# A cross-attention and FFN kernel: buffers per sample under way instead of per round, noise loaded into the state, one matmul per bias, another order of steps

**Profiler page.** One profiled execution on the slowest core, in us unless ns is written; L12 is line 12 of the kernel. 1 busy time (PEld: TensorE's weight loads), 2 busy tenths in 40 slices (PEclk: granted clock), 3 DMA queues, 4 the chain that ended last, 5 costly groups with the idle time before them and its releaser, 6 DMA issues.

```text
span 1277.4 us, 36778 instructions
## 1 busy us (share of the span) xinstructions
PE 1123.1 (88%) x15529; PEld 897.4 (70%) x15529; DVE 1027.4 (80%) x2044; ACT 691.8 (54%) x1434; POOL 479.9 (38%) x475
## 2 busy tenths in 40 slices
PE   6975769898999999999999999999999999988654
PEld 2554748696868787878777787878696968675532
DVE  3779786868798989898898989797979797667454
ACT  1444766363747475655656565757474747343332
POOL 1222042535353535344443536262626353313110
PEclk9988879999999999999999999999999999999876
DMA  8344620211110202020202010101010110100000
GB/s 278 109 143 172 210 88 17 92 42 41 44 46 8 81 2 74 15 74 15 73 15 68 21 61 28 62 27 61 27 61 28 55 47 2 34 2 21 14 13 8
DMA packets 33422, 72.81 MB, mean 57 GB/s; under 512 B 2301, under 2 KB 2325, under 8 KB 32106
## 3 DMA queue, kind: packets, MB, share of 16 engines
q1 hardware_dynamic: 32704, 70.36, 16.5%
q10 hardware_dynamic: 554, 0.09, 0.0%
HBM read 67.13 MB, written 3.31 MB: 55 GB/s over the span
## 4 chain that ended last, share of the span: by engine, by line
PE 55%; DVE 28%; issue 6%; ACT 4%; POOL 3%; DMA 3%; ACTq 0%; DVEq 0%; SPq 0%; POOLq 0%
PE psum L612 9%; PE psum L749 8%; PE psum L604 6%; DVE st L850 6%; PE psum L725 6%; PE psum L812 4%; PE psum L820 4%; PE psum L734 4%; PE psum L762 4%; DVE state L863 4%; DVE state L1054 2%; DVE hat L856 2%; POOL st L1265 2%; DVE quant L1133 2%; PE psum L621 2%
## 5 line engine op out<-in xcount | busy, mean ns | idle before, releaser
L1265 POOL TENSOR_TENSOR st<-st,const 100x1 f32<-100x1 f32 x176 | 118.7, 677 | 205.4 <-DVE st L853 205.0
L1268 POOL TENSOR_TENSOR xbig<-xtmp,xbig 128x512 f16<-128x512 f32 (+1 forms) x96 | 131.0, 1372 | 91.2 <-ACT xbig L1230 91.2
L1289 POOL TENSOR_TENSOR e<-e,st 128x600 f32<-128x600 f32 x48 | 58.0, 1208 | 281.7 <-DVE st L1022 281.7
L612 PE MATMUL psum<-w_w,S 128*100 128x512 f16 x576 | 136.4, 383 | 20.9 <-ACT S L1226 19.8
L1201 ACT ACTIVATE S<-psum 128x400 f16<-128x400 f32 x96 | 48.4, 504 | 190.6 <-PE psum L621 188.8
L612 PE MATMUL psum<-w_M,S 128*100 128x512 f16 x576 | 133.9, 382 | 2.1 <-DVE w_w L922 2.1
L1210 ACT ACTIVATE e<-psum,st,const 128x100 f32<-128x100 f32 x288 | 121.0, 435 | 6.3 <-DVE st L1016 5.2
L604 PE MATMUL psum<-S,w_A 128*128 128x100 f16 x2304 | 115.9, 207 | 8.0 <-ACT S L1201 4.4
L725 PE MATMUL psum<-S,xbig 128*128 128x100 f16 x2304 | 115.0, 211 | 8.7 <-ACT S L1204 6.1
L604 PE MATMUL psum<-S,w_w 128*128 128x100 f16 x2304 | 119.0, 210 | 3.2 <-DVE w_w L922 1.7
L604 PEld LDWEIGHTS psum<-S,w_w 128*128 128x128 f16 x2304 | 111.7, 99 | 12.8 <-issue 5.7
(11 more groups left out here) (161 smaller groups left out, 2438.1 us busy)
## 6 DMA issues: line engine op xcount, KB each, us to landing
xbig<-in_ctx SPq DMA_DIRECT2D x16, 1280.0 KB
cond<-cond_b SPq DMA_DIRECT2D x48, 200.0 KB
hbuf<-in_L_ffn_w SPq DMA_DIRECT2D x8, 1024.0 KB, 5.0
row_fb<-in_L_ffn_w SPq DMA_DIRECT2D x8, 1024.0 KB, 5.1
noise_x<-in_x SPq DMA_DIRECT2D x16, 200.0 KB
ffx<-in_x SPq DMA_DIRECT2D x16, 200.0 KB
out_x<-ffx SPq DMA_DIRECT2D x16, 200.0 KB
xbig<-in_ctx SPq DMA_DIRECT2D x16, 164.0 KB
```

The costliest lines, as they stand in the source:

```text
L612: mm = pe.matmul(bank[0:K, :], s[:, c, :], W[w][:, a, c, :], start=(first and c == 0 and a == 0), stop=(not first and c == C - 1))
L1265: pool.tensor_tensor(dst[0:n, :], var, col(MHALF, n), ALU.pow).then_inc(sm[kind], 1)
L1268: return pool.tensor_tensor(dst, src, hi, ALU.subtract)
L1289: pool.tensor_tensor(x[:, :, :], x[:, :, :], rinv[l].unsqueeze(2).to_broadcast([P, NT, K]), ALU.mult).then_inc(sm[kind], 1)
```

**Timings so far.**

| | us |
|---|---|
| time (median of 3 runs) | 1275.55 (1275.17 to 1275.85) |
| time of the profiled execution | 1279.3 |
| its span | 1277.4 |
| PE busy | 1123.1 (88%) |
| PE weight loads busy | 897.4 (70%) |
| DVE busy | 1027.4 (80%) |
| ACT busy | 691.8 (54%) |
| POOL busy | 479.9 (38%) |

**Reference program.**

```python
B, N, K, D, T = 16, 722, 100, 512, 3          # samples, context rows, slots, width, rounds
# x: (16, 100, 512), cond_1024: (16, 512), ctx_1024: (16, 722, 512)
noise = _layernorm(x)
x_in = _ln(ctx_1024, lnkv_g, lnkv_b);  k = x_in @ wk + bk;  v = x_in @ wv + bv
slots = q_mu + jnp.exp(q_logsig) * noise
for _ in range(T):
    prev = slots
    q = _ln(slots, lnq_g, lnq_b) @ wq + bq
    attn = jax.nn.softmax(jnp.einsum('bnd,bkd->bnk', k, q) / D ** -0.5, axis=-1) + 1e-8
    attn = attn / jnp.sum(attn, axis=1, keepdims=True)
    upd = jnp.einsum('bnk,bnd->bkd', attn, v)
    slots = upd @ wu + bu + prev
    h = _ln(slots, lnm_g, lnm_b) @ w1 + b1
    slots = jax.nn.gelu(h, approximate=False) @ w2 + b2 + slots
    slots = _ln(slots + x_cls[:, None, :], lnp_g, lnp_b)       # x_cls is cond_1024
x = x + slots
# FFN: layernorm, 8-bit activations and ternary weights (512 -> 2048 -> 512), gelu between
h = qlinear(layernorm(_layernorm(x), gamma, beta), w1, b1)
return x + qlinear(jax.nn.gelu(h, approximate=False), w2, b2)
```

**Modification.**

- There are three lanes; sample b works in lane b % 3. `state`, `S`, `F`, `phi`, `plo`, `rcol` and the statistics are indexed by the lane, not by the round, and there are three states, not four. `beta` writes the state in place.
- The waits that kept sample b off a buffer of sample b - 1 in the same round go (`tq_hi` on `W2b`, `s1a` and `beta` on `beta` or `f_x1`).
- x is loaded as noise into the lane's state, with a semaphore for each lane, once `f_x1` of sample b - 3 has read it; `noise_x` goes.
- The five bias rows lie in five partitions of one tile, and a selector of five rows picks one of them in a matmul over five rows.
- The three lists of steps are new. The FFN's lag is 4 slots at most, where it was 5.

```diff
-    ("T_q", 0, 1), ("x_lo", 3, 1), ("sq2", 2, 3), ("f_s2", 0, 5), ("x_hat", 4, 1), ("tq_hi", 0, 1), ("r_q", 2, 3),
...
+    ("c_load", 2, 3), ("Lb", 1, 2), ("rc2", 2, 3), ("f1o", 3, 4), ("x_lo", 5, 1), ("pm", 2, 3), ("f_g", 2, 4),
+    ("tq_hi", 0, 1), ("f_g", 3, 4), ("x_out", 4, 1), ("f_m", 0, 4), ("phi", 2, 3), ("q", 0, 1), ("tq_lo", 0, 1),
+    ("f_bi", 0, 4), ("qb", 0, 1), ("smax1", 1, 2), ("smax2", 1, 2), ("plo", 2, 3), ("f_g", 1, 4), ("x_T", 5, 1),
+    ("q_hi", 0, 1), ("U", 2, 3), ("Ub", 2, 3), ("f_m", 1, 4), ("f_m", 2, 4), ("q_lo", 0, 1), ("f_m", 3, 4),
+    ("f_sa", 0, 4), ("f_sb", 0, 4), ("f_sc", 0, 4), ("x_out", 5, 1), ("un1", 2, 3), ("exp", 1, 2), ("L", 0, 1),
+    ("rc1", 1, 2), ("un2", 2, 3), ("f_rn", 0, 4), ("rc2", 1, 2), ("f_q2", 0, 4), ("Lb", 0, 1), ("f_rn", 2, 4),
+    ("u_hi", 2, 3), ("f_T2", 0, 4), ("f_rn", 1, 4), ("pm", 1, 2), ("WU", 2, 3), ("f_T2o", 0, 4), ("f_q2", 1, 4),
+    ("phi", 1, 2), ("smax1", 0, 1), ("f_T2", 1, 4), ("smax2", 0, 1), ("u_lo", 2, 3), ("f_T2o", 1, 4), ("WUb", 2, 3),
+    ("f_rn", 3, 4), ("f_q2", 2, 4), ("s1a", 2, 3), ("plo", 1, 2), ("c_load", 1, 2), ("x_load", 0, 0), ("f_T2", 2, 4),
+    ("f_q2", 3, 4), ("U", 1, 2), ("f_T2o", 2, 4), ("s1b", 2, 3), ("s1c", 2, 3), ("f_T2", 3, 4), ("x_bn", 0, 0),
+    ("x_bn", 1, 0), ("x_bn", 2, 0), ("exp", 0, 1), ("Ub", 1, 2), ("rc1", 0, 1), ("un1", 1, 2), ("f_T2o", 3, 4),
+    ("un2", 1, 2), ("f2", 0, 4), ("r_m", 2, 3), ("hat_m", 2, 3), ("cond", 2, 3), ("u_hi", 1, 2), ("T_m", 2, 3),
+    ("WU", 1, 2), ("rc2", 0, 1), ("u_lo", 1, 2), ("WUb", 1, 2), ("x_bn", 3, 0), ("tm_hi", 2, 3), ("x_ag", 0, 0),
+    ("f_out", 0, 4), ("x_bn", 4, 0), ("tm_lo", 2, 3), ("x_bn", 5, 0), ("pm", 0, 1), ("x_ag", 1, 0), ("W1", 2, 3),
+    ("W1b", 2, 3), ("s1a", 1, 2), ("phi", 0, 1), ("U", 0, 1), ("x_r", 0, 0), ("gelu", 2, 3), ("x_hat", 0, 0),
+    ("s1b", 1, 2), ("s1c", 1, 2), ("plo", 0, 1), ("r_m", 1, 2), ("x_hat", 1, 0), ("Ub", 0, 1), ("h_hi2", 2, 3),
+    ("x_hi", 0, 0), ("hat_m", 1, 2), ("g_lo", 2, 3), ("T_m", 1, 2), ("x_hi", 1, 0), ("x_lo", 0, 0), ("tm_hi", 1, 2),
+    ("un1", 0, 1), ("W2", 2, 3), ("un2", 0, 1), ("x_lo", 1, 0), ("x_hat", 2, 0), ("cond", 1, 2), ("W2b", 2, 3),
+    ("f_load", 0, 3), ("tm_lo", 1, 2), ("t1", 2, 3), ("x_hat", 3, 0), ("x_hi", 2, 0), ("t2", 2, 3), ("t3", 2, 3),
+    ("u_hi", 0, 1), ("lnp", 2, 3), ("W1", 1, 2), ("u_lo", 0, 1), ("c_load", 0, 1), ("W1b", 1, 2), ("r_p", 2, 3),
+    ("WU", 0, 1), ("beta", 2, 3), ("gelu", 1, 2), ("h_hi2", 1, 2), ("WUb", 0, 1), ("g_lo", 1, 2), ("W2", 1, 2),
+    ("s1a", 0, 1), ("store", 0, 4), ("s1b", 0, 1), ("W2b", 1, 2), ("s1c", 0, 1), ("f_x1", 0, 3), ("r_m", 0, 1),
+    ("f_s1", 0, 3), ("hat_m", 0, 1), ("n_load", 0, 0), ("t1", 1, 2), ("t2", 1, 2), ("x_T", 0, 0), ("f_s2", 0, 3),
+    ("t3", 1, 2), ("lnp", 1, 2), ("cond", 0, 1), ("T_m", 0, 1), ("tm_hi", 0, 1), ("tm_lo", 0, 1), ("x_out", 0, 0),
+    ("W1", 0, 1), ("r_p", 1, 2), ("beta", 1, 2), ("W1b", 0, 1), ("f_r", 0, 3), ("gelu", 0, 1), ("sq1", 2, 2),
+    ("x_T", 1, 0), ("sq2", 2, 2), ("f_hat", 0, 3), ("r_q", 2, 2), ("h_hi2", 0, 1), ("g_lo", 0, 1), ("W2", 0, 1),
+    ("hat_q", 2, 2), ("T_q", 2, 2), ("x_out", 1, 0), ("f_be", 0, 3), ("W2b", 0, 1), ("tq_hi", 2, 2), ("x_hi", 3, 0),
+    ("f_q1", 0, 3), ("q", 2, 2), ("tq_lo", 2, 2), ("f_qa", 0, 3), ("x_lo", 2, 0), ("t1", 0, 1), ("f_qb", 0, 3),
+    ("t2", 0, 1), ("qb", 2, 2), ("x_T", 2, 0), ("x_lo", 3, 0), ("f_qc", 0, 3), ("q_hi", 2, 2), ("t3", 0, 1),
+    ("lnp", 0, 1), ("q_lo", 2, 2), ("x_out", 2, 0), ("r_p", 0, 1), ("f_qd", 0, 3), ("beta", 0, 1), ("L", 2, 2),
+    ("f_T", 0, 3), ("Lb", 2, 2), ("f_To", 0, 3), ("sq1", 1, 1), ("sq2", 1, 1), ("x_T", 3, 0), ("x_hat", 4, 0),
+    ("n_bn", 0, 0), ("r_q", 1, 1), ("hat_q", 1, 1), ("x_hi", 4, 0), ("f1", 0, 3), ("smax1", 2, 2), ("smax2", 2, 2),
+    ("x_lo", 4, 0), ("T_q", 1, 1), ("x_out", 3, 0), ("f1o", 0, 3), ("n_ag", 0, 0), ("f1", 1, 3), ("f1o", 1, 3),
+    ("tq_hi", 1, 1), ("x_T", 4, 0), ("n_hat", 0, 0), ("tq_lo", 1, 1), ("exp", 2, 2), ("n_r", 0, 0), ("f1", 2, 3),
+    ("f1o", 2, 3), ("n_beta", 0, 0), ("x_hat", 5, 0), ("q", 1, 1), ("qb", 1, 1), ("f1", 3, 3), ("sq1", 0, 0),
+    ("sq2", 0, 0), ("q_hi", 1, 1), ("r_q", 0, 0), ("L", 1, 1), ("rc1", 2, 2), ("hat_q", 0, 0), ("f_g", 0, 3),
+    ("T_q", 0, 0), ("x_hi", 5, 0), ("q_lo", 1, 1),
...
 LAST_STEPS = [
...
+    ("smax1", 2, 15), ("c_load", 2, 15), ("f1", 0, 14), ("smax2", 2, 15), ("f1o", 0, 14), ("exp", 2, 15),
+    ("f1", 1, 14), ("f1o", 1, 14), ("rc1", 2, 15), ("rc2", 2, 15), ("f1", 2, 14), ("pm", 2, 15), ("f_g", 0, 14),
+    ("f1", 3, 14), ("phi", 2, 15), ("f1o", 2, 14), ("plo", 2, 15), ("f_g", 1, 14), ("f_m", 0, 14), ("U", 2, 15),
+    ("f_bi", 0, 14), ("f_g", 2, 14), ("f1o", 3, 14), ("f_m", 1, 14), ("Ub", 2, 15), ("f_m", 2, 14), ("f_g", 3, 14),
+    ("f_m", 3, 14), ("un1", 2, 15), ("f_sa", 0, 14), ("un2", 2, 15), ("f_sb", 0, 14), ("u_hi", 2, 15),
+    ("u_lo", 2, 15), ("f_sc", 0, 14), ("WU", 2, 15), ("f_rn", 0, 14), ("f_rn", 1, 14), ("f_q2", 0, 14),
+    ("WUb", 2, 15), ("s1a", 2, 15), ("f_T2", 0, 14), ("f_rn", 3, 14), ("f_rn", 2, 14), ("f_q2", 1, 14),
+    ("s1b", 2, 15), ("f_T2o", 0, 14), ("f_T2", 1, 14), ("s1c", 2, 15), ("f_T2o", 1, 14), ("f_q2", 2, 14),
+    ("r_m", 2, 15), ("hat_m", 2, 15), ("f_T2", 2, 14), ("f_q2", 3, 14), ("T_m", 2, 15), ("f_T2o", 2, 14),
...
     row = {n: sb("row_" + n, [P, D]) for n in ROWS}
     fb1 = sb("row_fb1", [P, H])
     xtmp = [sb(f"xtmp{i}", [P, D]) for i in range(2)]
-    noise_x = sb("noise_x", [P, D])
     ffx = sb("ffx", [P, 2, D])
     ffn_x, f_hat = ffx[:, 0, :], ffx[:, 1, :]
-    state = [sb(f"state{j}", [P, D]) for j in range(ROUNDS + 1)]
+
+    state = [sb(f"state{j}", [P, D]) for j in range(LANES)]
     cond = [sb(f"cond{i}", [P, D]) for i in range(2)]
-    S = [sb(f"S{l}", [P, 2, C, K], F16) for l in range(ROUNDS)]
-    F = [sb(f"F{l}", [P, C, K]) for l in range(ROUNDS)]
+    S = [sb(f"S{l}", [P, 2, C, K], F16) for l in range(LANES)]
+    F = [sb(f"F{l}", [P, C, K]) for l in range(LANES)]
     e_bufs = [sb(f"e{i}", [P, NT, K]) for i in range(2)]
-    phi = [sb(f"phi{l}", [P, NT, K], F16) for l in range(ROUNDS)]
-    plo = [sb(f"plo{l}", [P, NT, K], BF16) for l in range(ROUNDS)]
-    rcol = [sb(f"rcol{l}", [P, K]) for l in range(ROUNDS)]
+    phi = [sb(f"phi{l}", [P, NT, K], F16) for l in range(LANES)]
+    plo = [sb(f"plo{l}", [P, NT, K], BF16) for l in range(LANES)]
+    rcol = [sb(f"rcol{l}", [P, K]) for l in range(LANES)]
     hat = [sb(f"hat{i}", [P, D]) for i in range(2)]
     hbuf = sb("hbuf", [P, H])
     quant = sb("quant", [P, D], BF16)
...
     E = spare1[:, 0:3 * C * P].rearrange("p (v c k) -> p v c k", v=3, c=C)
     M_raw = spare1.rearrange("p (c d) -> p c d", c=C)
     last_row = {n: spare2[:, i * D:(i + 1) * D] for i, n in enumerate(NORMED)}
-    bias_row = {"q": state[0][0:1, :], "k": state[1][0:1, :], "v": state[2][0:1, :], "1": state[3][0:1, :],
-                "u": ffx[0:1, 0, :]}
+
+    BIASES = ("q", "k", "v", "1", "u")
+    NBIAS = len(BIASES)
     vecs = hbuf[0:NV, 0:P]
-    e_last = hbuf[0:1, 2 * P:3 * P]
+    biases = hbuf[0:NBIAS, D:2 * D]
+    e_last = fb1[0:NBIAS, 0:NBIAS * P].rearrange("p (n k) -> p n k", n=NBIAS)
     cond2 = hbuf[0:B, 2 * D:3 * D]
     b2_row = hbuf[0:B, 3 * D:4 * D]
     vT = rcol[0][:, 0:NV]
...
             elif kind == "n_load":
-                after(sp, "s1a", 0, b - 1)
-                sp.dma_start(noise_x[0:K, :], ins["x"][b]).then_inc(sm["noise_in"], 16)
+                after(sp, "f_x1", 0, b - LANES)
+                sp.dma_start(state[lane][0:K, :], ins["x"][b]).then_inc(sm[f"noise_in{lane}"], 16)
...
-                    pe.wait_ge(sm["bias_in"], 16 * 5)
-                    pe.matmul(bank, e_last, bias_row[n], start=False, stop=True).then_inc(sm["h_br"], 1)
+                    pe.wait_ge(sm["bias_in"], 16 * NBIAS)
+                    pe.matmul(bank, e_last[:, BIASES.index(n), :], biases, start=False, stop=True).then_inc(sm["h_br"], 1)
...
         link(dve.memset(e_last, 0.0))
-        dve.memset(e_last[:, P - 1:P], 1.0).then_inc(sm["e_last_set"], 1)
+        dve.wait_ge(sm["ident"], 1)
+        dve.tensor_copy(e_last[:, :, P - 1], idf[0:NBIAS, 0:NBIAS]).then_inc(sm["e_last_set"], 1)
...
             elif kind == "sq1":
                 if l == 0:
                     after(dve, "n_beta", 0, b)
                 else:
                     after(dve, "beta", l - 1, b)
-                stats(("sq", l), (noise_x if l == 0 else state[l])[0:K, :], kind)
+                stats(("sq", lane), state[lane][0:K, :], kind)
...
             elif kind == "s1a":
                 after(dve, "WUb", l, b)
-                if l == 0:
-                    after(dve, "beta", 0, b - 1)
-                dve.scalar_tensor_tensor(out=state[l][0:K, :], in0=proj[buffer("proj", "WU", l, b)][0:K, :], scalar=col(IM, K),
-                                         in1=(noise_x if l == 0 else state[l])[0:K, :], op0=ALU.mult, op1=ALU.add
```

(76 more changed lines are left out.)

400 lines of the change are left out of this document (165 added, 235 removed), and 41 rows, old and new, of tables (FIRST_STEPS, LAST_STEPS, SLOT_LAG).

**Effect.** Run time went down by 3.5%.

The kernel after the change takes 1231.57 us (1230.84 to 1232.99) against 1275.7 us (1275.17 to 1277.41) for the kernel before: a ratio of 0.9653, 95% interval 0.9636 to 0.967, or 44 us less. The forecast was 1250 us, range 1220 to 1282.

A forecast was written before the change was run, and what follows sets the result against it. TensorE was taken to bound the kernel between about 300 and 1100 us, with only its idle time to save. 1275.5 less 12 (steady part), 6 (head) and 7 (tail) gives 1250.5 us; predicted 1250, range 1220 to 1282.

The forecast's parts named there:

- That TensorE bounds the steady part: Between about 300 and 1100 us TensorE is the limit, busy 95.8 of the 100 us from 600 to 700.
- the change can only save its idle time: Whole kernel: only TensorE idle time can go: about 50 us in first 200, 2.8 per period, 36 in last 77.
- Steady part: In the steady periods, a third of TensorE's idle time goes: 1 us a period, 12 us in all.
- Head: In the first 200 us, three samples start round 0 side by side, noise loaded early: 6 of 50 idle us saved.
- Tail: In the last 77 us, the last FFN starts earlier, part given back as work moved forward: 7 us saved.
- The way to the other side: Steady period: close WU, T_m, W1, W2 each wait 0.7 to 1.0 us; period grows about 2 us; slower, chance 0.19.
- The bias matmuls with five rows cost the same: In the head, the five bias matmuls over five rows instead of one add no time.

**Why the prediction was right.**

The time, 1231.6 us, lay in the forecast range (1220 to 1282 us) and on the forecast side, with 44 us saved where 25 us were forecast. Two of the three terms came near, one of them partly by luck, and the third, the head, was put at about a quarter of what it gave; the width of the range covered that. Main cause: a new static order of the steps keeps TensorE fed in three places. In one pair of profiles the head, up to the load of sample 6's context, is 22.3 us shorter (413.1 to 390.9), the nine steady periods after it 11.4 us (601.9 to 590.5) and the tail 14.6 us (262.4 to 247.8). About 6 us of TensorE's work (36 FFN products of 128x512 and 20 transposes, against 72 small matmuls; an estimate from the steady durations) went from the tail to the head, so at equal work the head gained some 28 us and the tail some 9 us. With everything but the order changed the kernel took 1272.2 us against 1273.1 us before it: the buffers save nothing by themselves. They permit one thing, that the first three samples run side by side.

The steps of the forecast in turn:

- **That TensorE bounds the steady part, and that the change can only save its idle time.** The first half was right, the second was not. Of the 48.3 us between the two profiles, 29.7 are idle time and 18.6 are busy time with the same matmuls. In the steady part, 8573 matmuls in both kernels, idle time went from 3.2 to 2.5 us a period, and busy time from 63.6 to 63.1 us at a full granted clock in both; no run separates the cause of the latter.
- **Steady part, 1 us in each of twelve periods, 12 us.** Near in size, partly by luck: 66.9 to 65.6 us a period, 11.4 us over nine, of which only 6.2 us are the idle time that the forecast meant to save. With the old buffers and the new steady and tail lists the nine periods took 590.3 us, those of the kernel after, so the order is what gives it. But up to 0.9 us a period is not the order's: in four profiles with the old steady list the nine periods took 601.9, 598.4, 595.8 and 594.2 us, in three with the new one 590.5, 590.3 and 590.1 us. So the order's share is some 4 to 12 us over nine periods, and the profile of the kernel before shown here is the longest of the four.
- **Head, 6 us.** The mechanism, samples side by side, was right, and the size was off by almost four: 22.3 us, and some 28 us at equal work. The forecast took 6 of the 50 us that TensorE idled in the first 200 us, with nothing in the rows to say how much. It also left out the clock. In the old head TensorE, having waited 2.9 and 1.2 us, ran the 48 matmuls of the first U in 4.20 us at a granted clock of 0.52, and the same 48 take 2.31 us in the steady part; from 80 to 120 us its granted clock averaged 0.74, between its two levels of 1.2 and 2.4 GHz. In the new head, with 274 matmuls instead of 85 from 100 to 120 us, it was 0.97 there, though its own first U, after waits of 6.3 and 2.2 us, still took 3.52 us. Of the 22.3 us, 14.6 are less idle time and 7.7 are less busy time, for about 6 us more work. The Trainium skill, "TensorE: Matmul & The Clock Gate", Part 1, says that the array's clock is either 1.2 or 2.4 GHz, set by how busy it has been lately; by that rule the matmuls that follow idle time can be slow as well, and the trace agrees (4.20 against 2.31 us).
- **Why the head gains.** In the kernel before, sample 1 may not enter round 0 until sample 0 has left it, since the round owns the buffers. When the new order was run with the old buffers, with 65 steps of samples 1 and 2 put back behind the steps that they then wait for, the load of sample 6's context came at 447.9 us instead of 390.9, TensorE was busy 61.7 us instead of 83.4 us from 100 to 200 us, and the whole kernel took 1282.7 us, against 1276.4 us for the kernel before on the same chip; its steady periods (65.6 us) and its tail (242.8 us) were as short as in the kernel after. So the parallel start is what the buffers buy, and it is in the head alone. How much of the 57 us a better order for the old buffers would win back was not tried; the old head reaches that point at 413 us with 6 us less of work, so what is shown is that the new head needs the new buffers, and not how much they are worth.
- **Tail, 7 us, what is left after part is given back as work moved forward.** Right in kind, and near in size once the moved work is taken off: 14.6 us in all, of which 5.8 are busy time, about the work moved to the head, and 8.9 are idle time. TensorE's waits for the FFN's quantised rows fell from 30.8 to 20.0 us. In the last stretch the old order stores six samples and the new one five: with the FFN's lag one slot shorter, one FFN fewer is left behind the last context. The old order's last four stores come 44, 36 and 32 us apart, a chain of FFNs that wait for one another; the state of the last sample was ready at 1234.3 us, but the one before the last FFN ended only at 1242.2 us, and the last one's first statistics, after the load of its x, began at 1246.9 us. With the new order the state is ready at 1195.9 us and those statistics begin at 1197.4 us. The numbers of matmuls in the two tails (2444 and 2460) don't show the moved work, since 36 long ones went and small ones came.
- **The way to the other side: a sample's WU, T_m, W1 and W2 close together, one more 0.7 to 1.0 us wait for each.** Such waits came, but few. A wait for S ahead of W1 is new, 0.7 us a period, and the one for the gelu's S stayed at 1.0 us; but a wait of 0.2 us ahead of q went, and those on hats, low parts and quant fell from 1.6 to 0.5 us a period, so the sum fell. The forecast looked only at the dense end of the slot, not at what the looser half of the slot no longer waits for. Its 2 us a period also don't come out of its own terms: a period holds three rounds, and four steps in each at 0.7 to 1.0 us would be 8 to 12 us.
- **The bias matmuls with five rows cost the same.** Right: eight such matmuls stand in both heads, 4.6 us busy with one row and 4.5 us with five.
- **Beside the forecast's steps: the lists don't add up.** The new head before old slots took 1260.5 us and the old head before new slots and tail 1260.9 us, 13 and 12 us saved where both together save 44. When the old head met the new slots, the load of sample 6's context came 12 us later than before, some 6 us of it for the moved work and the rest at the seam, and the new tail behind the old slots even cost 21 us (1294.4 us).

**What to carry to other kernels.**

When every engine runs one static list, judge a new list by stretch: cut both traces at an event that comes once a sample, compare time, idle time and busy time of each stretch, and size the head, the steady period and the tail apart. Count the matmuls of each stretch by shape, since nearly equal totals (4527 and 4507 here) can hide work that moved from one stretch to another. Take several profiles of the old kernel before a small gain per period is put down to the change. Here the buffers that belonged to a stage instead of an item cost nothing in the steady state, where items are a stage apart anyway; they stood in the way in the fill, where several items could be in the same stage at once. Take the three parts of a schedule over together: here neither the new head nor the new tail gave its gain beside the old steady order.
